# Cross-attention and a mixture of experts on one core: experts in two phases, in tiles of 128 rows

## What was changed

Slots go on past the attention, and all engines walk through one common list of them. Phase 0 holds groups 0 to 5 (2400 tokens, 45 tiles), phase 1 groups 6 and 7 (800 tokens, 20 tiles); each has its own z_list and its own table. A tile has 128 rows. The first tile stands at slot 139, behind the last attention slots (128 to 135), with the routing of groups 6 and 7 in the slots between the tiles (to slot 154). The tiles of phase 1 follow directly those of phase 0. Groups 0 to 5 are read back, added and stored in the slots of phase 1's tiles, groups 6 and 7 after the last tile. The final sum and store move from GpSimd and ScalarE's queue to VectorE and SyncE's queue. Routing of each group comes 4 to 5 slots earlier in the attention. The rounded first part of k and q is written by ScalarE straight from PSUM, and no longer by VectorE. Both gelu inputs of a tile lie in one PSUM bank and are signalled together.

```diff
-    NEXT = {"cT": 0, "k": 1, "xT": 3, "q": 4, "v": 9}
-    ZT_AT, LOGITS_AT, PLACE_AT = 7, 10, 2
-    SUMS_AT = {6: 0, 8: 1}
-    NORMALISE_AT, O_AT = {7: (0, 1), 9: (2, 3)}, 14
-    FIRST_NORM_AT, SECOND_NORM_AT, LIST_AT = 12, 0, 4
-    LAST_SLOT = ALL + 3 * UNITS + 0
...
+    USUAL = {"x stats": -26, "x scalars": -24, "xn": -22, "cT": -16, "k": -15, "k low": -14, "xT": -13, "q": -12,
+             "q low": -11, "v": -7, "add bias": 12, "sums 0": 22, "sums 1": 24, "norm 0": 23, "norm 1": 25, "O": 26,
+             "x2": 27, "scalars": 28, "zn": 31, "twice": 32, "residual": 33, "zT": 34, "logits": 38, "shift": 39,
+             "exp": 40, "first": 41, "second": 42, "weigh": 43, "place": 46, "placed": 47, "list": 48}
+    SECOND_LAST = {"zn": 127, "twice": 128, "residual": 129, "zT": 130, "logits": 134, "shift": 135, "exp": 136,
+                   "first": 137, "second": 138, "weigh": 138, "place": 139, "placed": 140, "list": 141}
+    LAST = {"sums 0": 134, "sums 1": 136, "norm 0": 135, "norm 1": 137, "O": 138, "x2": 139, "scalars": 140,
+            "zn": 142, "twice": 143, "residual": 144, "zT": 143, "logits": 144, "shift": 145, "exp": 146,
+            "first": 147, "second": 148, "weigh": 148, "place": 149, "placed": 150, "list": 151}
+    TILES_FROM = 139
...
     TOK = B * T
-    TILE, HALVES = 2 * C, 2
-    PER_EXPERT = (TOK + TILE - 1) // TILE
-    TILES = (2 * TOK + NE * (TILE - 1)) // TILE
+    PHASES = 2
+    GROUPS = (range(0, G - 2), range(G - 2, G))
+    HALVES = (1, 1)
+    PHASE_TOK = [len(r) * NT for r in GROUPS]
+    TILE = [C * h for h in HALVES]
+    PER_EXPERT = [-(-PHASE_TOK[q] // TILE[q]) for q in range(PHASES)]
+    TILES = [(2 * PHASE_TOK[q] + NE * (TILE[q] - 1)) // TILE[q] for q in range(PHASES)]
+    ALL_TILES = sum(TILES)
     ROW, ROW_ID, ROW_W = C + 4, C, C + 1
     W1_COLS, W_COLS = HF + FC, HF + FC + FC * C
     SKIP = 100000.0
-    ZBUF, YBUF = 5, 8
+    ZBUF, YBUF, BACKBUF = 5, 8, 4
+    TOTAL_AT = (130, 151)
+    TABLE_AT = (131, 152)
+    BACK_FROM = TILES_FROM + TILES[0] + 2
+    LAST_SLOT = TILES_FROM + ALL_TILES + 4
+
+    def back_slot(g):
+
+        return BACK_FROM + 3 * g if g in GROUPS[0] else LAST_SLOT - 1
+
+    def phase_of(i):
+
+        return (0, i) if i < TILES[0] else (1, i - TILES[0])
...
-            for i in range(TILES):
+            def load_rows(i):
+                q, n = phase_of(i)
+                if n == 0:
+                    sp.wait_ge(tiles_known, q + 1)
+                    for g in GROUPS[q]:
+                        sp.wait_ge(listed[g], 2 * BG * 16)
                 if i >= ZBUF:
                     sp.wait_ge(y_weighed, i - ZBUF + 1)
                     sp.wait_ge(z_turned, i - ZBUF + 1)
-                row = sp.value_load(tile_row[0:1, i:i + 1], min_val=0, max_val=NE * TOK - TILE)
-                sp.dma_start(z_in[i % ZBUF][:], z_list[bass.ds(row, TILE)].rearrange("(h p) c -> p h c", p=C)
+                row = sp.value_load(tile_row[q][0:1, n:n + 1], min_val=0, max_val=NE * PHASE_TOK[q] - TILE[q])
+                sp.dma_start(z_in[i % ZBUF][:, 0:HALVES[q]],
+                             z_list[q][bass.ds(row, TILE[q])].rearrange("(h p) c -> p h c", p=C)
                              ).then_inc(z_loaded[i % ZBUF], 16)
-            for p in range(YBUF):
-                sp.wait_ge(y_scattered[p], len(range(p, TILES, YBUF)) * HALVES * 16)
+
             y_back_rows = y_list.rearrange("(k t b) c -> k t b c", k=2, t=T)
-            for g in range(G):
-                wait(sp, out_stored[g % 3], g // 3 * 16)
+
+            def load_back(g):
+
+                if g in (GROUPS[0][0], GROUPS[1][0]):
+                    tiles = TILES[0] if g == GROUPS[0][0] else ALL_TILES
+                    for p in range(YBUF):
+                        results = [HALVES[phase_of(i)[0]] for i in range(p, tiles, YBUF)]
+                        sp.wait_ge(y_scattered[p], sum(results) * 16)
+                wait(sp, out_stored[g % BACKBUF], g // BACKBUF * 16)
                 for k in range(2):
-                    sp.dma_start(y_back[g % 3][:, k].rearrange("t (b c) -> t b c", b=BG),
-                                 y_back_rows[k][:, BG * g:BG * g + BG]).then_inc(y_loaded[g % 3], 16)
+                    sp.dma_start(y_back[g % BACKBUF][:, k].rearrange("t (b c) -> t b c", b=BG),
+                                 y_back_rows[k][:, BG * g:BG * g + BG]).then_inc(y_loaded[g % BACKBUF], 16)
+
+            def store(g):
+                sp.wait_ge(out_summed, g + 1)
+                sp.dma_start(out[g * BG:g * BG + BG].rearrange("b t c -> t b c"),
+                             y_back[g % BACKBUF][:, 1].rearrange("t (b c) -> t b c", b=BG)
+                             ).then_inc(out_stored[g % BACKBUF], 16)
+
+            for s in range(TILES_FROM - 2, LAST_SLOT + 1):
+                ahead = range(0, ZBUF - 1) if s == TILES_FROM - 2 else (s - TILES_FROM + ZBUF,)
+                for i in ahead:
+                    if i < ALL_TILES:
+                        load_rows(i)
+                for g in GROUPS[0]:
+                    if back_slot(g) == s:
+                        load_back(g)
+                    if back_slot(g) + 5 == s:
+                        store(g)
+            for g in GROUPS[0]:
+                if back_slot(g) + 5 > LAST_SLOT:
+                    store(g)
+            for g in GROUPS[1]:
+                load_back(g)
+            for g in GROUPS[1]:
+                store(g)
+            for p in range(BACKBUF):
+                sp.wait_ge(out_stored[p], len(range(p, G, BACKBUF)) * 16)
...
+            def hidden(i):
+                rows = TILE[phase_of(i)[0]]
+                pe.wait_ge(z_copied, i + 1)
+                pe.wait_ge(w_copied, i + 1)
+                wait(pe, gelu_done, i - 1)
+                for f in range(FC):
+                    last = nc.tensor.matmul(ps[:, BANK_HID + i % 2, f * rows:(f + 1) * rows],
+                                            w_now[i % 3][:, f * C:(f + 1) * C], z_cols[i % 2][:, 0:rows],
+                                            start=True, stop=True)
+                last.then_inc(hid_filled, 1)
...
+                i = s - TILES_FROM
+                if i == -2:
                     pe.wait_ge(late_loaded, LATE_LOADS)
-                e = nc.tensor.value_load(tile_expert[0:1, i:i + 1], min_val=0, max_val=NE - 1)
-                pe.wait_ge(gelu_done, (i + 1) * FC)
-                wait(pe, y_summed, i - 1)
-                for h in range(HALVES):
-                    for f in range(FC):
-                        last = nc.tensor.matmul(ps[:, BANK_Y + i % 2, h * C:(h + 1) * C],
-                                                hid[i % 2][:, f, h * C:(h + 1) * C],
-                                                experts_w[:, bass.ds(e, 1), W1_COLS + f * C:W1_COLS + (f + 1) * C
-                                                          ].rearrange("p o c -> p (o c)"),
-                                                start=(f == 0), stop=(f == FC - 1))
-                last.then_inc(y_filled, 1)
-
-            for i in range(-2, TILES):
-                if i + 2 < TILES:
+                    pe.wait_ge(nd_copied, 2 * G)
+                if 0 <= i + 2 < ALL_TILES:
                     turn_rows(i + 2)
-                if 0 <= i + 1 < TILES:
+                if 0 <= i + 1 < ALL_TILES:
                     hidden(i + 1)
-                if i >= 0:
+                if 0 <= i < ALL_TILES:
                     back(i)
...
                 elif what == "k":
                     wait(act, k_lo_done, g)
+                    wait(act, k_written, g * 16 * len(K_PARTS))
+                    nc.scalar.activation(k_part[:, 0], src[:, 0:NT], ACT.Identity, bias=cols[:, 1:2]
+                                         ).then_inc(k_hi_done, 1)
                     last = nc.scalar.activation(k_f[:], src[:, 0:NT], ACT.Identity, bias=cols[:, 1:2])
...
+                    last = nc.scalar.activation(hid[i % 2][:, f, 0:rows],
+                                                ps[:, BANK_HID + i % 2, f * rows:(f + 1) * rows], ACT.Gelu,
+                                                bias=w_now[i % 3][:, HF + f:HF + f + 1])
+                last.then_inc(gelu_done, 1)
...
+                if g + 1 in GROUPS[q]:
+                    step(nc.vector.tensor_copy(picked[:, :, 0], counted[:, :, 2 * BG]))
+                else:
+                    step(nc.vector.memset(picked[:, :, 0], 0.0))
...
+            def add_back(g):
+
+                dve.wait_ge(y_loaded[g % BACKBUF], (g // BACKBUF + 1) * 32)
+                back = y_back[g % BACKBUF]
+                nc.vector.tensor_tensor(back[:, 0], back[:, 0], back[:, 1], ALU.add).then_inc(y_added, 1)
+                dve.wait_ge(y_added, g + 1)
+                dve.wait_ge(res_ready, g + 1)
+                nc.vector.tensor_tensor(back[:, 1], back[:, 0],
+                                        x_all[:, BG * g:BG * g + BG].rearrange("t b c -> t (b c)"), ALU.add
```

(191 more changed lines are left out.)

317 lines of the change are left out of this document (122 added, 195 removed).

## What the kernel has to compute

```python
# x: (32, 100, 128), ctx_1024: (32, 1444, 128), float32; 16 heads of 8
x = x + xattn(layernorm(x), ctx_1024, ctx_1024, Wq, bq, Wk, bk, Wv, bv, Wo, bo)   # scores / sqrt(8), causal mask, softmax
z = layernorm(layernorm(x)) * ln_g + ln_b        # the layer's own input is layernorm(x)
probs = softmax(z @ rW + rb)                     # 8 experts
topv, topi = top_k(probs, 2)                     # weights w = topv / sum(topv)
hid = gelu(z @ W1 + b1)                          # 128 -> 256, in each expert
outs = hid @ W2 + b2                             # 256 -> 128
x = x + (layernorm(x) + sum over the 2 experts of outs * w)
```

## Where the time went without the edit

| | |
|---|---|
| median of 3 executions | 446.4 us (445.75 to 447.58) |
| profiled execution | 443.41 us, span 441.5 us, mean granted TensorE clock 0.881 |
| busy: TensorE, VectorE, ScalarE, GpSimd | 313.3, 272.8, 182.0, 201.4 us |
| z_list writes of the last three groups | 24 issues, 264.7 to 308.0 us |
| loads of tiles from z_list | 32 issues, 311.5 to 380.3 us |
| scatters into y_list | 64 issues, 322.1 to 402.9 us, 0.97 us busy each |
| read back of y_list | 16 issues, 405.1 to 427.4 us; per group two sums of 0.69 us on VectorE, or 0.69 and 1.26 us |
| stores of the output | 8 issues, 410.7 to 435.3 us |

### Profiler output for the unedited kernel

The page is one execution under the profiler, slowest core; times in us unless marked ns, Lnnn a source line. Parts: engine busy times, 40 slices in busy tenths (PEclk is TensorE's granted clock), DMA queues, the critical chain, the costliest instruction groups (busy, mean ns, idle before and its releaser), DMA issues.

```text
span 441.5 us, 10091 instructions
## 1 busy us (share of the span) xinstructions
PE 313.3 (71%) x3398; PEld 229.2 (52%) x3398; DVE 272.8 (62%) x798; ACT 182.0 (41%) x424; POOL 201.4 (46%) x303
## 2 busy tenths in 40 slices
PE   2218899999999999999999978130598999820000
PEld 1115566667676676776756745120487887720000
DVE  4635658779888899898887964546155565520321
ACT  2004355484484654735726425120465666500000
POOL 7890101030362561643706437467067777774121
PEclk9999999999999999999999985555599999985555
DMA  3488778898968988675772301011233334211552
GB/s 86 148 231 213 225 182 257 226 257 206 227 200 219 233 226 185 181 218 158 200 218 80 80 0 40 0 39 34 66 87 104 112 102 114 84 38 39 163 170 74
DMA packets 61666, 63.17 MB, mean 143 GB/s; under 512 B 9792, under 2 KB 58436, under 8 KB 61616
## 3 DMA queue, kind: packets, MB, share of 16 engines
q1 hardware_dynamic: 52518, 53.93, 45.3%
q0 software_dynamic: 5120, 6.69, 5.2%
q10 hardware_dynamic: 3978, 1.91, 1.6%
HBM read 40.00 MB, written 23.40 MB: 144 GB/s over the span
## 4 chain that ended last, share of the span: by engine, by line
PE 50%; DVE 15%; DMA 11%; POOL 10%; issue 9%; SPq 2%; ACT 1%; POOLq 0%; DVEq 0%; ACTq 0%
PE ps L439 10%; PE ps L376 8%; PE ps L523 5%; PE ps L535 5%; PE ps L420 4%; PE ps L379 4%; PE ps L423 4%; DMA z_in<-z_list 3%; POOL z_list L1154 3%; DMA v_all<-y_list 3%; DVE maxima L751 3%; POOL y_list L1172 2%; PE ps L463 2%; DMA out<-v_all 2%; PE ps L515 1%
## 5 line engine op out<-in xcount | busy, mean ns | idle before, releaser
L586 ACT ACTIVATE probs<-ps 100x400 f32<-100x400 f32 x128 | 64.0, 501 | 100.6 <-PE ps L423 100.2
L751 DVE TENSOR_REDUCE maxima<-ps 100x4 fp32r<-100x400 f32 x128 | 72.8, 572 | 34.1 <-PE ps L379 30.2
L1154 POOL DMA_INDIRECT z_list<-rows_out,row_at x64 | 64.3, 1004 | 28.4 <-issue 23.5
L376 PE MATMUL ps<-causal,ident_r 100*100 100x400 f32 x128 | 55.7, 435 | 0.9 <-DVE maxima L751 0.9
L1121 POOL TENSOR_TENSOR ln<-ln,minus_half 100x4 f32<-100x4 f32 x8 | 8.2, 1022 | 91.4 <-DVE ln L720 91.4
L439 PE MATMUL ps<-probs,v_all 100*32 100x100 f32 x1024 | 49.6, 266 | 0.0
L420 PE MATMUL ps<-shifts,picks 116*100 116x400 f32 x128 | 48.1, 376 | 0.0
L439 PE MATMUL ps<-probs,den_mask 100*32 100x100 f32 x1024 | 46.6, 255 | 0.0
L423 PE MATMUL ps<-q_blk,k_rows 128*100 128x400 f32 x128 | 45.2, 353 | 0.0
L379 PE MATMUL ps<-k_blk,q_rows 128*100 128x400 f32 x128 | 45.0, 351 | 0.0
L1172 POOL DMA_INDIRECT y_list<-cs_or_y,y_at x32 | 31.3, 978 | 22.6 <-DVE y_at L977 14.7
(11 more groups left out here) (179 smaller groups left out, 575.8 us busy)
## 6 DMA issues: line engine op xcount, KB each, us to landing
k_split<-k_part SPq DMA_DIRECT2D x32, 200.0 KB
q_split<-q_part SPq DMA_DIRECT2D x32, 200.0 KB
k_blk<-k_split SPq DMA_DIRECT2D x64, 100.0 KB, 3.8
q_rows<-q_split SPq DMA_DIRECT2D x16, 400.0 KB, 5.2
q_blk<-q_split SPq DMA_DIRECT2D x64, 100.0 KB, 2.2
k_rows<-k_split SPq DMA_DIRECT2D x16, 400.0 KB, 4.1
z_in<-z_list SPq DMA_DIRECT2D x32, 132.0 KB
v_all<-y_list SPq DMA_DIRECT2D x16, 200.0 KB
```

Of the source, the lines that this page charges most:

```text
L376: nc.tensor.matmul(bank, ident_r[:], causal[:].rearrange("p j t -> p (j t)"), start=True, stop=False)
L586: nc.scalar.activation(probs[:, s % 4].rearrange("p j t -> p (j t)"), ps[0:T, BANK_ST + s % 2, 0:NT], ACT.Exp).then_inc(exped, 1)
L751: nc.vector.tensor_reduce(maxima[:, N % 2, at:at + HS], ps[0:T, BANK_S + s % 2, 0:NT].rearrange("p (j t) -> p j t", j=HS), AX_X, ALU.max). ...
L1154: pool.indirect_dma_start(z_list, bass.IndirectOffsetOnAxis(row_at[:, BG * k + b:BG * k + b + 1], 0), rows_out[:, g % 2, k, b], None).then ...
```

## Timing with the edit

Run time went up by 6.2%.

The changed kernel takes 473.95 us (median; 471.33 to 476.24) against 446.07 us before: a ratio of 1.062 (95% interval 1.054 to 1.070), 28 us slower where about 20 us less was forecast. The profiled span is 474.2 us against 441.5, so 32.7 us longer.

What follows compares the result with a forecast made beforehand. The prediction took the return of five load buffers as the tiles' bound (1.7 us each). Its terms, 273 + 110 + 20 + 3 + 2 + 13, give 421 us of span; 5 us more for the timed median make 426 us, range 411 to 440.

Steps and rivals of the forecast that it cites:

- The attention was said to stay as it is: Attention stage, ending at 271.1 us before: the prediction took it as unchanged and gave it no added time.
- The first tile at about 273 us: Start of the tiles, right behind the attention: group 5 listed and loaded by about 273 us, 40 us earlier than before.
- 1.7 us a tile, 110 us for 65: Tile stage: issue, load, wait and freeing of one of 5 buffers take 5 us / 3 a tile, 110 us.
- 20 us for routing and sums, 3 us for the clock: Tile stage: routing of groups 6 and 7 and VectorE's sums add 20 us, TensorE's partly low clock 3 us.
- GpSimd's 104 us as a lower bound: Tile stage: 65 scatters plus 16 list writes on GpSimd, 81 x 1.28 us, take 104 us at least.
- 13 us of read back, 2 us for the last landing: Kernel's end: last scatter lands in 2 us; reading back two groups, summing and storing take 13 us, 23 us less.
- The warning case: Tile stage: weight loads at half clock throughout make 65 tiles take 162 us, time 473 us; slower had chance 0.08.

## Review

### Why the prediction was wrong

Forecast were 426 us (411 to 440), a gain of about 20 us. The kernel took 473.95 us, 28 us more than before (ratio 1.062, 1.054 to 1.070). The main cause is two costs of about equal size that came with the phases and outweighed them: tiles of 128 rows, and routing slots that stretch the attention. With tiles of 256 rows again and the routing four slots later, the two phases took 438.5 us, 7.6 us less than the kernel before (0.983, 0.976 to 0.991). Against the changed kernel, large tiles alone took off 14.1 us (459.82 us), late routing alone 18.6 us (455.38 us), both 35.5 us. So even without the two costs the phases give 7.6 us and not 20.

- **The attention was said to stay as it is.** This step failed, and no term stood for it. The last exponential came at 294.4 us in place of 268.0. The diff moves each group's routing four slots earlier, and the prediction passed that over as harmless. There VectorE has the normalisations and the maxima to do as well, and TensorE's next use of a shared PSUM bank had to wait for VectorE to read the logits out of it (waits of up to 1.4 us). Behind four of these waits TensorE ran at the lower clock for some 3 us (0.53 granted from 176 to 179 us at one such place). Up to 260 us, longer waits for other engines make some 13 us of the 24 lost since 60 us, the clock about 6 by an estimate; 5 are open. With the routing four slots later, and two steps of the first layer norm with it, the last exponential came at 270.3 us. Which of the moved slots does most of it was not run apart; the trace names the logits' bank first.
- **The first tile at about 273 us.** It came at 304.0, 31 us late, 26 of them from the attention. The mechanism was right: from the last exponential to the first tile passed 9.6 us in place of 45.8.
- **1.7 us a tile, 110 us for 65.** The 32 tiles that nothing disturbed took 1.86 us each, so this term is near in size, 5 us too small over these tiles. The reason given was that a tile waits for one of five buffers to come back. That holds only in part: with eight buffers these tiles took 1.73 us. The whole kernel took 11 us less, mostly in the stretch where read backs and stores stand between the loads in SyncE's queue: 2.0 us a tile in place of 2.55. The sum had no price for TensorE's own work: 1.5 us for a tile of 128 rows against 2.1 for one of 256.
- **20 us for routing and sums, 3 us for the clock.** Too small. The first 18 tiles, with the routing of two groups between them, took 2.86 us each at a granted clock of 0.66, and the 12 tiles with read backs 2.55 us at 0.78. From the first transpose to the last scatter passed 156.4 us, where 133 were forecast. Over 1.7 us a tile, the first 20 tiles took 24 us more, the 32 undisturbed ones 5 and the last 12 10 us; 8 us more passed between the last transpose and the last scatter. How much of that is the clock and how much are waits in the engines' order was not measured apart. The Trainium skill's page "TensorE: Matmul & The Clock Gate", section "HAM oscillation — how this bites in real kernels", tells of a matmul kernel whose small blocks of work, with waits for DMA between them, let the clock swing between its levels while larger blocks stay at the full one. The 12 tiles with read backs agree: TensorE waited up to 2.6 us for a load there at a clock of 0.78, and with eight buffers these waits are gone and the clock is 0.95. In the first 18 tiles, at 0.66, TensorE waited for VectorE and ScalarE and not for loads, so that is another case.
- **GpSimd's 104 us as a lower bound.** Right and not binding: with small tiles GpSimd was busy for 81 of the 148 us from 304 to 452 us. In the kernel with large tiles and late routing, 96 DMAs at 1.28 us make 123 of its 138 us from first transpose to last scatter, and from its first scatter on GpSimd never waited longer than 0.3 us. There it is the bound, and it caps what the phases can gain.
- **13 us of read back, 2 us for the last landing.** Right: 13.8 us, where 15 were forecast, passed from the last scatter's start to the end, in place of 38.6.
- **The warning case.** The prediction's slower case was half clock throughout, at 473 us (its own terms, without the 3 us for the clock, add up to 475). The time agrees by chance, not the mechanism: the undisturbed stretch ran at a clock of 0.96, and the 26 us that the attention lost are no part of that case.

What the prediction should have priced first is the tile size by itself. In the kernel before, with one phase and nothing changed but 57 tiles of 128 rows, the time was 464.56 us, 18 us more (ratio 1.037, 1.028 to 1.046). A small tile took 1.83 us against 2.23 for a large one, and 57 x 1.83 is far above 32 x 2.23. In the changed kernel 65 tiles at the undisturbed 1.86 are 121 us. Forty large ones at 2.23 would be 89, but their 80 scatters take GpSimd 102 us at 1.28 each, and the 16 list writes come on top. The large tiles gave back 14.1 us there.

### What to carry to other kernels

Halving a tile halves only what scales with rows. Before pricing a smaller tile, list what each step pays regardless (here the load's latency, the copy of the weights, the register loads, and the part of TensorE's work that doesn't shrink) and multiply by the new count. Work moved "a few slots earlier" in a software pipeline isn't free when the engine that must free a shared bank is busy in those slots: look at who releases the bank there. A stage that moves into the gaps of another lengthens both, so price the interleaved tiles apart from the undisturbed ones.

### What the runs showed of the hardware

TensorE's clock falls inside a stream of matmuls that looks dense in the page's slices. In the changed kernel's attention TensorE was busy for 2.15 of 3.5 us around a wait of 1.3 us, and then ran for about 3 us at half clock, where a scores matmul took 0.66 us in place of 0.43; this happened four times. But around waits of 1.78 and 1.38 us earlier in the same kernel it was busy for 1.72 and 2.12 of 3.5 us and kept the full clock. So neither a wait's length nor the busy time around it tells by itself, and what does is not shown.

A load of 66 KB stood in the chain with 1.80 us at the least, one of 132 KB with 2.27 us.

A tile of half the rows kept TensorE busy for 1.5 us in place of 2.1.
